# Perceiver block on one core: cross-attention scores of the next pair moved to the end of a step, the last pair's dense attention placed inside the feed-forward part

### What does this kernel compute?

```python
def xattn(m1, m2):                       # one softmax over 1601 keys, no heads
    q = layernorm(m1, g1, b1) @ Wq + bq
    k = layernorm(m2, g2, b2) @ Wk + bk
    v = layernorm(m2, g2, b2) @ Wv + bv
    return softmax(q @ k.T * E ** -0.5) @ v @ Wo + bo

def attn(x):                             # 16 heads of 32, 64 rows a sequence
    q, k, v = heads(x @ Wq + bq), heads(x @ Wk + bk), heads(x @ Wv + bv)
    s = clip(q @ k.T / sqrt(32), -1e5, 1e5) + einsum('bhid,ijd->bhij', q, rel_emb[i - j])
    p = softmax(s); p = p / (p.sum(-1) + 1e-8)
    return (p @ v) @ Wo + bo

def ffn(x):                              # weights rounded to -1, 0, 1
    return gelu(x @ ternary(W1).T + b1) @ ternary(W2).T + b2

x = x + xattn(ln(x), ctx_768)
x = x + attn(ln(x))
x = x + ffn(ln(x))
```

### What does the change do?

The broadcast of the key factors becomes a copy on ScalarE (`spread_factors`) and a true transpose on TensorE, which takes both sequences at once; VectorE reads these factors in PSUM, and the raw scores are copied to SBUF. The scores of pair `n+1` are computed at the end of step `n`, between its other TensorE work. In a step the query rows of the dense tile come first, then the turned factors. GpSimd's multiplication of the probabilities by the factors is gone: VectorE does it after the transpose, in place of ScalarE's copy (`pt_scale`). The skew store and load are issued by ScalarE in place of SyncE. GpSimd takes over two 128x1024 operations of the dense softmax. The second pass of the input norm is folded into the first, and the constant of the query side is summed by GpSimd and ScalarE in place of eight one-column products. The value-weight products move from ahead of the first scores into step 0. Steps 8 and 9 are gone: the rest of pair 7 is placed inside the feed-forward loop, whose first half starts when four pairs are ready, and the ternary weights are prepared from step 7 on.

```diff
-        LAST = NT + 2
+        LAST_T = NT - 1
+        ORDER = (0, 1, 3, 2)
+        PLACE = {ch: i for i, ch in enumerate(ORDER)}
+        AHEAD = 8
+        Z6_AT, PROBS_AT, VALUES_AT, O_AT, Z7_AT, EXP_AFTER = 1, 6, 8, 9, 12, 2
+        HID = (W[2], W[0])
...
+                wms, following = magnitudes(n), magnitudes(n + 1)
+                more = n + 1 < NT
+                for k in range(NG + 1):
+                    if more:
+                        load_nat(n + 1, k)
+                    if k in (1, 3, NG) and (1, 3, NG).index(k) + 2 < len(wms):
+                        load_wm(wms[(1, 3, NG).index(k) + 2])
+                if n == 0:
+                    sp.wait_ge(s["vbias_ps"], 1)
+                    for i in range(1, 4):
+                        sp.dma_start(aw[i], A["aw"][i]).then_inc(s["dense_loaded"], 16)
+                if n + 2 < NT:
+                    load_x(n + 2)
+                if more:
+                    load_kt(n + 1, 2)
+                if len(wms) > 5:
+                    load_wm(wms[5])
+                if n + 2 < NT:
+                    load_kt(n + 2, 0)
+                    load_kt(n + 2, NCH)
+                    load_kt(n + 2, 1)
+                for i in following[0:2]:
                     load_wm(i)
...
-            def p_scale(p):
-
-                for i, sl in enumerate(PARTS):
-                    pool.wait_ge(s["exp_done"], 3 * p + i + 1)
-                    pool.tensor_tensor(sc[:, sl], sc[:, sl], rb[:, sl], ALU.mult).then_inc(s["p_scaled"], 1)
...
+            def radd(t):
+
+                pool.wait_ge(s["clip_done"], t + 1)
+                pool.wait_ge(s["skew_loaded"], 32 * (t + 1))
+                pool.tensor_tensor(ssb, ssb, rsk, ALU.add).then_inc(s["radd_done"], 1)
+
+            def probs_scale(t):
+
+                pool.wait_ge(s["row_scale_step"], 5 * (t + 1))
+                pool.tensor_tensor(psb, psb, rows16[:, 4, :].unsqueeze(2).to_broadcast([P, H, L]), ALU.mult).then_inc(s["probs_ready"], 1)
...
+            def spread_factors(p, g):
+
+                n, m = group(g)
+                act.wait_ge(s["rs_ready"], 2 * p + (1 if g < 2 else 2))
+                at_least(act, s["rb_ps"], 4 * p)
+                act.copy(spread[0:m, 4 * g:4 * g + n, :].rearrange("p n (u q) -> p (n u) q", u=2),
+                         rs[p % 2][0:m, 8 * g:8 * g + 2 * n].unsqueeze(2).to_broadcast([m, 2 * n, L])).then_inc(s["factors_spread"], 1)
+
+            def scores_out(p, ch):
+
+                n = CW if ch < NCH else TAIL
+                act.wait_ge(s["chunk_scored"], 4 * p + PLACE[ch] + 1)
+                act.copy(sc[:, chunk(ch)], S[ch][:, 0:n]).then_inc(s["scores_taken"], 1)
...
+            def skew_store(t):
+
+                act.wait_ge(s["relative_taken"], HC * (t + 1))
+                act.dma_start(skew, gs.rearrange("p h r -> p (h r)")).then_inc(s["skew_stored"], 16)
+
+            def skew_load(t):
+
+                act.wait_ge(s["skew_stored"], 16 * (t + 1))
+                at_least(act, s["radd_done"], t)
+                for v in range(2):
+                    src = bass.AP(tensor=skew.tensor, offset=v * L * H * REL + L - 1, ap=[[H * REL - 1, L], [REL, H], [1, L]])
+                    act.dma_start(rsk[v * L:(v + 1) * L, :, :], src).then_inc(s["skew_loaded"], 16)
+
...
-                        for u in range(2):
-                            dst = W[g][u * L:(u + 1) * L, i * P:(i + 1) * P] if g < 3 else U[u * L:(u + 1) * L, DC:DC + TAIL]
-                            one = rs[p % 2][0:m, 2 * j + u:2 * j + u + 1].to_broadcast([m, L])
-                            ins = pe.matmul(dst, one, ident_f[0:m, 0:m], start=True, stop=True)
+                        dst = W[g][:, i * P:(i + 1) * P] if g < 3 else S[3][:, 0:TAIL]
+                        ins = pe.transpose(dst, spread[0:m, 4 * g + i, :], ident_f[0:m, 0:m])
...
+            for ch in ORDER:
+                scores(0, ch)
+
+            def value_product():
+
+                pe.wait_ge(s["wvo_loaded"], 32)
+                pe.wait_ge(s["scores_taken"], 4)
+                for m in range(KC):
+                    for e in range(KE):
+                        ins = pe.matmul(S[m], wvT[:, e, m * P:(m + 1) * P], wo[:, e, :], start=(e == 0), stop=(e == KE - 1))
+                    ins.then_inc(s["xvo_ps"], 1)
...
-                if p is not None:
-                    key_factors(p)
-                    scores(p, 0)
-                    scores(p, 1)
-                if n == NT:
+                more = p + 1 < NT
+                if t is not None:
+                    q_rows(t)
+                key_factors(p)
+                if n == 0:
+                    value_product()
+                if n == LAST_T:
                     small_sums()
                 if t is not None:
-                    q_or_k(t, n, W[0], awq, "q_ps")
-                if p is not None:
-                    scores(p, 2)
-                    scores(p, 3)
+                    k_rows(t)
+                if n == LAST_T:
+                    small_max()
+                turn_probs(p, 0)
                 if t is not None:
-                    q_or_k(t, n, W[1], awk, "k_ps")
+                    relative(t)
                 if r is not None:
-                    if n == NT:
-                        pe.wait_ge(s["small_step"], 7)
-                    att_values(r, n)
-                if t is not None:
-                    relative(t, n)
-                if p is not None:
-                    turn_probs(p, 0)
-                    turn_probs(p, 1)
-                    weighted(p, 0)
-                    turn_probs(p, 2)
-                    weighted(p, 1)
+                    att_values(r)
+                turn_probs(p, 1)
+                weighted(p, 0)
+                turn_probs(p, 2)
+                weighted(p, 1)
+                turn_probs(p, 3)
+                weighted(p, 2)
+                weighted(p, 3)
+                if more:
+                    x_turn(p + 1)
                 if t is not None:
                     att_scores(t)
-                if p is not None:
-                    turn_probs(p, 3)
-                    weighted(p, 2)
-                    weighted(p, 3)
+                if n == 0:
+                    value_mean()
+                    value_bias()
+                if r is not None:
+                    att_o(r)
+                turn_context(p)
+                if more:
+                    a_rows(p + 1)
                 if t is not None:
                     values(t)
-                if p is not None and p + 1 < NT:
-                    x_turn(p + 1)
-                if r is not None:
-                    att_o(r, n)
-                if p is not None:
-                    turn_context(p)
-                    xattn_o(p)
-                    if p + 1 < NT:
-                        a_rows(p + 1)
+                if more:
+                    scores(p + 1, ORDER[0])
+                xattn_o(p)
                 if r is not None:
                     z_turn(r)
+                if more:
+                    scores(p + 1, ORDER[1])
+                    scores(p + 1, ORDER[2])
+                y_turn(p)
                 if t is not None:
-                    att_turn(t, n)
-                if p is not None:
-                    y_turn(p)
-
-            for n in range(LAST):
+                    att_turn(t)
+                if more:
+                    scores(p + 1, ORDER[3])
+
+            for n in range(NT):
                 step(n)
+            q_rows(LAST_T)
+            k_rows(LAST_T)
+            relative(LAST_T)
+            att_values(LAST_T - 1)
+            att_o(LAST_T - 1)
+            values(LAST_T)
+            att_scores(LAST_T)
 
...
-                    pe.wait_ge(s["z_low_ready"], NT if h else NT)
+                    pe.wait_ge(s["z_low_ready"], NT if h else NT // 2)
...
+                if i == Z6_AT:
+                    z_turn(LAST_T - 1)
+                if i == PROBS_AT:
+                    att_turn(LAST_T)
+                if i == VALUES_AT:
+                    att_values(LAST_T)
+                if i == O_AT:
+                    att_o(LAST_T)
+                if i == Z7_AT:
+                    z_turn(LAST_T)
...
+                src = W[ch] if ch < NCH else S[3]
+                dve.wait_ge(s["rb_ps"], 4 * p + ch + 1)
+                dve.wait_ge(s["scores_taken"], 4 * p + PLACE[ch] + 1)
+                dve.tensor_tensor_reduce(sc[:, chunk(ch)], src[:, 0:n], sc[:, chunk(ch)], 1.0, -3.0e38, ALU.mult, ALU.max,
                                          sm(MX + ch)).then_inc(s["chunk_scaled"], 1)
 
...
+            def pt_scale(p, g):
+
+                n, m = group(g)
+                dve.wait_ge(s["pt_turned"], 4 * p + g + 1)
+                at_least(dve, s["tile_weighted"], NJ * p + (4 * (g - 1) if g >= 2 else 0))
+                dve.tensor_tensor(pT[g % 2][0:m, 0:n, :].rearrange("p n (u q) -> p (n u) q", u=2),
```

(156 more changed lines are left out.)

657 lines of the change are left out of this document (324 added, 333 removed).

### What did one profiled run look like?

How to read it: one execution, slowest core, us unless ns; L and a number is a source line. 1 busy time by engine, 2 the same in 40 slices (tenths; PEclk the granted TensorE clock), 3 DMA queues, 4 the chain that set the end, 5 groups by cost and what they waited for, 6 DMA issues and landing times.

```text
span 762.5 us, 11198 instructions
## 1 busy us (share of the span) xinstructions
PE 585.5 (77%) x4533; PEld 352.1 (46%) x4533; DVE 352.5 (46%) x789; ACT 184.3 (24%) x428; POOL 206.3 (27%) x152
## 2 busy tenths in 40 slices
PE   4895858559974995599579748974997825999997
PEld 2742436336543643464455335643645512444443
DVE  5821532471275128324821580185135053996534
ACT  0221114121413331241124122413331210222121
POOL 0232324130504131332315030504101005993000
PEclk9797979968995998599779968995998965999999
DMA  8909808924770674079227904770360300440101
GB/s 334 394 14 390 361 17 295 309 64 178 261 233 14 257 235 179 14 301 283 88 91 275 317 16 168 248 241 15 111 194 0 85 1 28 165 139 1 56 1 55
DMA packets 41619, 122.49 MB, mean 161 GB/s; under 512 B 19544, under 2 KB 21336, under 8 KB 36704
## 3 DMA queue, kind: packets, MB, share of 16 engines
q1 hardware_dynamic: 41568, 121.78, 45.7%
HBM read 111.28 MB, written 10.49 MB: 160 GB/s over the span
## 4 chain that ended last, share of the span: by engine, by line
PE 41%; DVE 22%; DMA 20%; POOL 7%; issue 5%; ACT 3%; SPq 1%; DVEq 0%; POOLq 0%
DVE area L1030 10%; DMA skew<-area 7%; PE s_ps L964 7%; PE w_ps L951 7%; PE s_ps L710 7%; DMA area<-in_kt_dram 6%; PE w_ps L725 5%; DMA area<-skew 5%; PE w_ps L689 5%; POOL area L397 5%; PE u_ps L798 3%; PE s_ps L662 2%; ACT area L529 1%; PE w_ps L822 1%; DVE area L1102 1%
## 5 line engine op out<-in xcount | busy, mean ns | idle before, releaser
L1030 DVE BATCH_NORM_STATS2 area<-area 128x6 f32<-128x384 f32 (+1 forms) x208 | 98.9, 544 | 6.1 <-DMA area<-in_nat_dram 6.1
L1071 DVE CUSTOM_DVE_ANT_0 area<-s_ps,area 128x512 f32<-128x512 f32 (+1 forms) x32 | 17.8, 574 | 150.0 <-PE s_ps L710 150.0
L798 PE MATMUL u_ps<-area 128*64 128x384 f32 (+1 forms) x416 | 74.1, 501 | 11.5 <-ACT area L492 11.5
L710 PE MATMUL s_ps<-area 128*64 128x512 f32 (+1 forms) x384 | 69.4, 511 | 6.8 <-DMA area<-in_kt_dram 6.8
L403 POOL TENSOR_TENSOR area<-area 128x512 f32<-128x512 f32 (+1 forms) x24 | 31.0, 1322 | 155.9 <-ACT area L483 155.9
L689 PE MATMUL w_ps<-area 128*64 128x128 f32 x384 | 38.1, 386 | 39.8 <-POOL area L397 39.8
L951 PE MATMUL w_ps<-area 128*128 128x512 f16 x256 | 62.0, 387 | 6.5 <-DVE area L1201 6.5
L725 PE MATMUL w_ps<-area 128*128 128x128 f32 x512 | 63.1, 283 | 0.0
L725 PEld LDWEIGHTS w_ps<-area 128*128 128x128 f32 x512 | 60.2, 197 | 6.2 <-issue 5.7
L397 POOL TENSOR_TENSOR area<-area 128x16 f32<-128x16 f32 (+1 forms) x16 | 39.2, 2447 | 87.7 <-DVE area L1045 87.7
L408 POOL TENSOR_TENSOR area<-area 128x1 f32<-128x1 f32 x16 | 8.8, 547 | 196.0 <-DVE area L1141 196.0
(11 more groups left out here) (153 smaller groups left out, 864.5 us busy)
## 6 DMA issues: line engine op xcount, KB each, us to landing
area<-in_nat_dram SPq DMA_DIRECT2D x48, 768.0 KB, 8.5
area<-in_kt_dram SPq DMA_DIRECT2D x24, 1536.0 KB, 7.2
area<-in_wf_dram SPq DMA_DIRECT2D x32, 256.0 KB, 8.2
skew<-area SPq DMA_DIRECT2D x8, 1024.0 KB, 8.0
area<-in_wf_dram SPq DMA_DIRECT2D x16, 512.0 KB, 3.4
area<-in_aw_dram SPq DMA_DIRECT2D x4, 1024.0 KB, 11.9
area<-skew SPq DMA_DIRECT2D x16, 256.0 KB, 5.0
area<-in_x_dram SPq DMA_DIRECT2D x8, 256.0 KB, 7.4
```

The source lines that it names most:

```text
L710: ins = pe.matmul(S[ch][u * L:(u + 1) * L, 0:n], a_sb[:, c, u * L:(u + 1) * L], x[:, u, c, :], start=(c == 0), stop=(c == KC - 1))
L798: ins = pe.matmul(U[u * L:(u + 1) * L, 0:DC], pT[g % 2][0:m, i, u * L:(u + 1) * L], nat[0:m, j, u, :], start=(j == 0), stop=(j == NJ - 1))
L1030: dve.bn_stats(st[b][0:m, 2 * j + u, :], nat[0:m, j, u, :]).then_inc(s["key_stats"], 1)
```

### What were the times without the change?

| what | value |
| --- | --- |
| time before, median of 3 runs (lowest to highest) | 765.09 us (761.77 to 765.3) |
| the profiled execution, its own time | 764.4 us |
| its span in the profile | 762.5 us |
| busy: PE, DVE, POOL, ACT | 585.5 (77%), 352.5 (46%), 206.3 (27%), 184.3 (24%) us |
| DMA moved, mean rate | 122.49 MB, 161 GB/s |
| the value-weight products, L662 and L666 on PE | from 35.69 to 51.39 us of the span |
| first key factors (L689) of pair 0 start | 51.31 us |
| last PE work of the step of pair 7 (L871) starts | 582.24 us |
| the two further steps end and the first hidden product (L951) starts | 644.65 us |
| one PE group of 128x128 transposes, L785, 8 of them | 1.09 us |
| the eight one-column products of L653 | 0.95 us |

### What was predicted before the run?

TensorE, the busiest engine, was taken to bound the kernel with its work plus waits at fixed places. From 765 us, 78 for six steps, 20 at the start and 31 at the end gave 636, stated as 638, between 602 and 682.

### Did it help?

Change in run time: -9.8%.

The changed kernel takes 690.75 us in the median (685.29 to 706.33, 4 runs) against 764.41 us before (761.77 to 765.3): a ratio of 0.9018 with a 95% interval of 0.8942 to 0.9094. The profiled execution took 693.69 us, its span is 692.0 us. The forecast was 638 us, between 602 and 682. So the kernel is faster, but by 74 us and not by 126. Some executions of a kernel are in a slower state, here the run of 706.33 us, and without such runs the changed kernel's median is 687.80 us (685.29 to 693.69).

A forecast was written before the change was run, and what follows sets the result against it.

The forecast's parts named there:

- next scores in place of waits: In each step, the next pair's scores and other work fill TensorE's waits of 5.7, 4.9 and 2.5 us, 13.1 us together.
- Steps 1 to 6: forecast 58 us each: Steps fall from 71.0 us: less 13.1 of waits and 3.5 of work, plus 3.5 still waiting; 78 us less over six.
- 3.5 were forecast: TensorE work saved per step: half the factors' matmuls, about 2.5 of 4.8 us, and 0.95 us of one-column products.
- the term of 3.5 us: Added per step: next statistics and first norm still wait behind VectorE's dense softmax, which waits for the skew trip.
- the forecast's way to a slower kernel: Skew trip beside context loads stretches from 13.5 to some 38 us; steps about 80 us, kernel 771 us; slower, chance 0.03.
- The start: forecast 20 us: At the start, 15.7 us of value-weight products go into step 0's gaps and scores overlap statistics: 20 us less.
- The end: forecast 31 us: After step 7, two extra steps of 62 us leave about 25 us of work, plus 6 for ternary weights: 31 less.

### Why was the prediction right in direction and wrong in size?

**The main cause of the gain** is that the next pair's scores are computed at the end of a step. With the skew trip (the store to DRAM and the load by which the relative scores are shifted) issued by SyncE in both kernels, the scores at the start of a step took 747.53 us and at its end 670.03: their place made 77.5 us. With the trip on ScalarE, as in the change, the scores at the start took 766.9 us in the fastest run and 787 to 792 in the other three, in place of 690.75, and so were no faster than the kernel before (764.38 us). All the other parts together, without the scores' place and with the trip on SyncE, gave 2.2% (747.53 against 765.18 us, 95% interval 1.7 to 2.7%). What the place is worth without these other parts was not measured.

The forecast was 638 us, and the kernel took 690.75. In the traces some 36 us of the miss lie in steps 1 to 6, 17 at the start and 9 at the end, less 4 us in step 7 that were not forecast.

**The direction** was forecast, and the reason given for it, next scores in place of waits, held. Its size was understated: at the start of a step the scores and the load of their third chunk are 14.0 us of the chain that leads from the exponentials through weighting, context loads and statistics to the next step. The forecast counted only idle time that could be filled.

**Steps 1 to 6: forecast 58 us each, measured 64.0.** This is 36 us of the miss. TensorE's busy time fell by 3.0 us a step where 3.5 were forecast, but the agreement is partly luck. The products of the key factors became a quarter as many (48 to 12), not half, and fell by 3.6 us in place of 2.5, and the one-column products by another 1.0; scores and weighting, with the same number of matmuls, took 3.2 us longer.

The step that failed is the term of 3.5 us for what still waits behind the dense softmax and the next pair's statistics, with the skew trip at 8.2 and 5.3 us as in the trace before. TensorE waits for the transpose of the first norm 22.4 us in step 1 and 7.8 us in the mean of steps 2 to 6. Two bounds lie behind it.

The first is the skew trip. The change takes its issue from SyncE, where the wait for the store held four of the next pair's context loads back, and gives it to ScalarE, where nothing holds them. Store and load together then took 19.6 to 29.8 us, and the load, 15.5 to 21.6 us, leads the chain to the first norm in steps 1 to 5. With SyncE issuing the trip again the load took 5.1 us in the median. Step 1 fell from 67.8 to 57.2 us, steps 2 to 6 from 63.2 to 60.7 us, and the kernel to 670.03 us, 20.7 us less, or 17.8 us less than the changed kernel without its run of 706.33 us. Part of what steps 2 to 6 gained is a difference between executions, as another kernel with the same steps as the changed one had 61.7 us there. This stretching was the forecast's way to a slower kernel, with steps of 80 us; it came, and the longest step was 67.8 us. Issuing on SyncE has its own price: the wait for the first norm stayed at 8.3 us in steps 2 to 6, as the chain then leads through the store of some 8 us and a context load of 6.0 to 8.3 us held back behind it.

The second bound is seen with the trip left out after pair 0, in a kernel that took 664.84 us. Its steps 2 to 6 took 58.8 us, about the forecast figure, though the forecast had counted a trip in it. In each of them the wait for the first norm was still 6.67 us, and so it was in step 6 of the changed kernel, where the skew load is off the chain. There the chain runs through GpSimd's powers for the next pair (2.9 and 2.0 us), the row operations of the softmax, the last six statistics (2.9 us) and the norm, in queues that keep their order. So even without a trip the wait that the forecast put at 3.5 us is nearly twice that. When VectorE and GpSimd did the first norm ahead of those statistics, with the trip in place, the total of that wait fell from 72.5 to 52.6 us and that of the second norm's transpose grew from 8.8 to 16.3 us. What this is worth in time stays open, as those runs spread from 667 to 683 us and the skew load still led the chain. A trip that neither runs beside the context loads nor holds them back was not tried.

Where SyncE's issuing saved time in steps 2 to 6 is only in part explained. Of 12.6 us over five steps 8.6 us are TensorE's busy time, with the same matmuls at a granted clock of 0.92 in place of 0.89, and 4.1 us the wait for the second norm's transpose. Another 2.5 us are the wait for ScalarE's copy of the values, which had stood behind the issue of the store: 1.75 us a step in place of 2.25. Against these the wait for the first norm grew by 2.6 us. TensorE's weighting after the wait for the values took 3.9 to 4.5 us in all six steps of the changed kernel and 2.8 us, at the full rate, in three of six with SyncE issuing. The length of the wait alone does not decide this: with the scores at the start of a step it was 2.25 us as well, and the weighting took 2.8 us in all six. What raised the clock stays open.

In the Trainium skill, "DMA: Bandwidth & Descriptors", section "Issuing engines are not separate DMA queues", transfers started by different engines are said to end up on the same 16 DMA engines and to interleave. The trace agrees: two loads of 256 KB took 18.8 us with six context loads of 768 KB issued beside them, and 4.5 us in step 7, where there are none.

**The start: forecast 20 us, measured 2.6 at the factors of step 1.** The forecast took the 15.7 us of value-weight products off and did not count what comes in their place. The scores of pair 0 now stand ahead of the first factors with 11.1 us of TensorE work and a wait of 3.9 us for their third chunk, so the first factors start at 50.49 us in place of 51.31 (at 47.6 to 48.1 us in the traces of three other kernels with the same start). In step 0 the value-weight products and the scores of pair 1 are then added. Part of this is a matter of where one reads: at the factors of step 1 the changed kernel has also done that pair's scores and the query rows, some 12 us of work that the kernel before had still ahead. These 12 us should come back in step 7, which no longer holds them, but it is only 4.0 us shorter: TensorE waits 10.2 us for the first norm in that step, in which VectorE, now with the first ternary weights, is busy for 28.2 us in place of 18.4. In the three other kernels the factors of step 1 start at 99.3 to 100.8 us, which would make the gain 3.9 to 5.4 us in place of 2.6. This part rests on the traces; no run isolates it.

**The end: forecast 31 us, measured 21.7, and step 7 another 4.0.** The mechanism holds. With the rest of pairs 6 and 7 put back ahead of the feed-forward part, the end took 169.0 us in place of 154.9, and 151.9 to 155.2 us in the five traces that leave its order alone. From the point at which the forecast begins, the last TensorE work of step 7, the gain is 180.3 - 157.5 = 22.8 us. The term is too large by 8 to 9 us. TensorE still stands idle for 15.2 us of the end, 8.6 of them ahead of the second feed-forward product, where VectorE has not yet split the result of the first; no run isolates what of this the forecast missed.

### What carries over to other kernels?

Before an operation is moved, ask in which loop of dependencies it stands, not only which gap it may fill: over seven steps the same scores cost 77.5 us more at the start of a step than at its end, though a step holds only 8.7 to 10.1 us of them. Before a transfer is moved to another issuing engine, ask what its wait was holding back there: SyncE's wait for the skew store also kept the bulk loads away from the load that others wait for. That hold has its price too, as a bulk load held back led the chain in its place. And a transfer that leads the chain is not all of the wait behind it: only taking the trip away showed a chain of queued small operations beneath it, which left 6.7 of the 7.8 us.

### What did the runs show of the hardware?

A small load on a second queue got little of the DMA engines beside bulk loads. In the 19 us of the stretched load the busy share was near full, and both queues moved on (page of the DMA in that stretch: packets, MB, share of 16 engines):

```profile
q1 hardware_dynamic: 1251, 5.48, 80.5%
q10 hardware_dynamic: 2080, 0.52, 18.9%
```

The load moved 0.52 MB in 2,080 packets (some 250 bytes each) while SyncE's queue, with the six context loads and a few of at most 256 KB, moved 5.48 MB in 1,251 packets. It had 18.9% of the engines' time and needed all the 19 us.

A long wait on TensorE cost more than its length. Windows of the changed kernel around the wait of 8.3 us, the granted clock third from the end:

```profile
281.00:285.00 4.00, 0.00 (x0) 0.00 (x0) 3.52 (x11) 0.00 (x0) 2.48 (x2) 0.50 0.75 310
285.30:287.00 1.70, 1.66 (x8) 1.66 (x9) 0.00 (x0) 0.51 (x1) 1.29 (x1) 0.50 0.00 0
```

The clock had fallen to half, 1.2 GHz, while TensorE stood idle and was still there when it began again: the four transposes took 1.11 us, and 0.66 us in step 0, where the wait was 1.0 us. After shorter waits it varied: after 2.25 us of wait for the values the 16 products that follow took 3.9 to 4.5 us in six of six steps of the changed kernel, and 2.8 us in six of six with the scores at the start of a step. Over the kernel, with the same 4,171 matmuls, TensorE's busy time is 556.3 us in the changed kernel and 545.4 us with the trip on SyncE, at mean granted clocks of 0.909 and 0.926.
